# Gelu written back into its PSUM banks, the plain projection accumulated onto it, and the probabilities copied by VectorE

## The edit

There are three PSUM slots for the convolution instead of two, and no banks for the plain projection. Gelu reads a slot and writes its result back into it; the plain projection of the tile is then accumulated onto it by TensorE (`add_plain`, one tile later in TensorE's order), and one VectorE pass adds the slot to x and sums (`add_x`). A slot is free for the next convolution when that pass is done (`y_done`). So that Gelu's result and the projection have one scale, the batch norm's scale and bias are folded into the weights at set-up. The copies of the transposed probabilities go from ScalarE to VectorE, the squares stand at other places of ScalarE's order, and VectorE's order within a block is new. The set-up of the weights changes a little (not shown in full).

```diff
@@ -433,16 +414,28 @@
 
                 h, s = divmod(n, STRIPS)
                 y0 = row_half * HROWS
+                dst = conv_ps[:, n % SLOTS, row_half, :]
                 for dx in range(3):
-                    nc.tensor.matmul(conv_ps[:, n % 2, row_half, :], Wt[:, h * PASSES + dx, :],
+                    nc.tensor.matmul(dst, Wt[:, h * PASSES + dx, :],
                                      T[:, k % 2, 1 + y0:1 + y0 + HROWS, 1 + s * COLS + dx:1 + s * COLS + dx + COLS],
                                      start=dx == 0, stop=False)
                 if n == 0:
                     until(pe, low_in[k % 2][row_half], 48 * (RING // 2 * i + k // 2 + 1))
                 shifted = Tlow[:, k % 2, :].rearrange("p (y x) -> p y x", x=TW)
-                return nc.tensor.matmul(conv_ps[:, n % 2, row_half, :], Wt[:, h * PASSES + LOW, :],
+                return nc.tensor.matmul(dst, Wt[:, h * PASSES + LOW, :],
                                         shifted[:, y0:y0 + HROWS, 1 + s * COLS:1 + s * COLS + COLS],
                                         start=False, stop=True)
+
+            def add_plain(k, n, at):
+
+                h, s = divmod(n, STRIPS)
+                until(pe, gelu_done, at + 1)
+                for row_half in range(2):
+                    y0 = row_half * HROWS
+                    last = nc.tensor.matmul(conv_ps[:, n % SLOTS, row_half, :], Wt[:, h * PASSES + PLAIN, :],
+                                            T[:, k % 2, y0:y0 + HROWS, 2 + s * COLS:2 + s * COLS + COLS],
+                                            start=False, stop=True, skip_group_check=True)
+                last.then_inc(out_done, 1)
 
 
             for m in range(2):
@@ -459,49 +452,47 @@
             def body(i):
                 for k in range(RING):
                     t, kb, m, mk = RING * i + k, k % BLOCKS, RING * i + k + 2, (k + 2) % RING
-                    image_ended = kb == 0 and not (isinstance(t, int) and t == 0)
+                    first = isinstance(t, int) and t == 0
+                    image_ended = kb == 0 and not first
                     for n in range(TILES):
-                        h, s = divmod(n, STRIPS)
                         at = TILES * t + n
                         if n == 0:
                             until(pe, t2_copied, T2G * t + 2)
-                        if n != 1:
-                            until(pe, gelu_done, at - 1)
-                            conv_half(i, k, n, 0)
-                        if n == 0:
+                            until(pe, y_done, at - 2)
+                            conv_half(i, k, 0, 0)
                             if fronted(m) and not late(k):
                                 logits(m, i + (k + 2) // RING, mk, 0)
                             turn_probs(t, kb, T2G - 1)
-
-                            until(pe, gelu_done, at)
+                            if not first:
+                                add_plain((k - 1) % RING, TILES - 1, at - 1)
+                            until(pe, y_done, at - 1)
                             conv_half(i, k, 1, 0)
                             if fronted(t + 1):
                                 turn_probs(t + 1, (k + 1) % BLOCKS, 0)
                             until(pe, t2_copied, T2G * (t + 1))
+                        elif n > 1:
+                            until(pe, y_done, at - 2)
+                            if n == 2 and image_ended:
+                                until(pe, group_copied, 2 * i + k // BLOCKS)
+                            conv_half(i, k, n, 0)
                         if n == 1 and fronted(m) and late(k):
                             logits(m, i + (k + 2) // RING, mk, 0)
                         if n == 2 + late(k) and fronted(m):
                             turn_logits(m, 1)
                         conv_half(i, k, n, 1).then_inc(conv_done, 1)
-                        until(pe, out_added, at)
                         if n == 1 and image_ended:
                             group_means(2 * i + k // BLOCKS - 1)
-                            until(pe, group_copied, 2 * i + k // BLOCKS)
-                        for row_half in range(2):
-                            last = nc.tensor.matmul(
-                                out_ps[:, row_half, :], Wt[:, h * PASSES + PLAIN, :],
-                                T[:, k % 2, 1 + row_half * HROWS:1 + (row_half + 1) * HROWS, 2 + s * COLS:2 + s * COLS + COLS],
-                                start=True, stop=True)
-                        last.then_inc(out_done, 1)
                         if n == late(k) and fronted(m):
                             turn_logits(m, 0)
                         if n == 1 + late(k) and fronted(m):
                             logits(m, i + (k + 2) // RING, mk, 1)
                         if n < 3 and fronted(t + 1):
                             turn_probs(t + 1, (k + 1) % BLOCKS, n + 1)
+                        if n > 0:
+                            add_plain(k, n - 1, at - 1)
 
             passes(pe, body)
-            pe.wait_ge(out_added, TILES * LAST)
+            add_plain(RING - 1, TILES - 1, TILES * LAST - 1)
             group_means(B - 1)
 
 
...
@@ -523,15 +514,6 @@
             def exponent(m):
                 act.wait_ge(sub_done, 2 * m + 2)
                 nc.scalar.activation(E[:, :, :], E[:, :, :], ACT.Exp).then_inc(exp_done, 1)
-
-            def copy_probs(t, buf, g):
-                if g == 0:
-                    until(act, out_done, TILES * (t - 1))
-                act.wait_ge(t2_done, T2G * t + g + 1)
-                first, rows = GROUPS[g]
-                nc.scalar.activation(T[:, buf, first + 1:first + 1 + rows, 2:2 + W],
-                                     tr16[:, 0:rows * W].rearrange("p (y x) -> p y x", x=W), ACT.Copy)\
-                    .then_inc(t2_copied, 1)
 
             def shift_probs(t, buf, part):
 
@@ -555,9 +537,7 @@
 
 
 
-            SQUARES = [{3: (0,), 4: (1,), 5: (2,)},
-                       {0: (-3,), 1: (-2,), 2: (-1, 0), 4: (1,), 5: (2,)},
-                       {0: (-3,), 1: (-2, -1), 3: (0,), 4: (1, 2), 5: (3,)}]
+            SQUARES = {0: (-2, -1), 2: (0,), 3: (1,), 4: (2,), 5: (3,)}
 
             def squares(k, t, tiles):
                 for n in tiles:
@@ -567,36 +547,28 @@
             exponent(0)
             take_pos(2)
             exponent(1)
-            for g in range(T2G - 1):
-                copy_probs(0, 0, g)
-                if g in (1, 3):
-                    shift_probs(0, 0, g // 2)
+            for part in range(2):
+                shift_probs(0, 0, part)
 
             def body(i):
                 for k in range(RING):
                     t = RING * i + k
-                    image_ended = k % BLOCKS == 0 and not (isinstance(t, int) and t == 0)
                     for n in range(TILES):
                         h = n // STRIPS
                         at = TILES * t + n
                         if n == 0:
-                            copy_probs(t, k % 2, T2G - 1)
-                        if n < T2G - 1 and fronted(t + 1):
-                            copy_probs(t + 1, (k + 1) % 2, n)
-                        if n == 0 and image_ended:
-                            squares(k, t, (-2, -1))
+                            squares(k, t, SQUARES[0])
                         act.wait_ge(conv_done, at + 1)
-                        until(act, y_done, at - 1)
-                        nc.scalar.activation(G[:, n % 2, :], conv_ps[:, n % 2, :, :].rearrange("p a b -> p (a b)"),
-                                             ACT.Gelu, bias=gb[:, h:h + 1], scale=gs[:, h:h + 1])\
-                            .then_inc(gelu_done, 1)
+                        whole = conv_ps[:, n % SLOTS, :, :].rearrange("p a b -> p (a b)")
+                        nc.scalar.activation(whole, whole, ACT.Gelu, scale=gs[:, h:h + 1]).then_inc(gelu_done, 1)
                         if n in (1, 3) and fronted(t + 1):
                             shift_probs(t + 1, (k + 1) % 2, n // 2)
                         if n == 2 + late(k) and fronted(t + 2):
                             exponent(t + 2)
 
                             nc.scalar.activation(warm[:, :], neghalf[:, :], ACT.Gelu)
-                        squares(k, t, SQUARES[k % BLOCKS].get(n, ()))
+                        if n > 0:
+                            squares(k, t, SQUARES.get(n, ()))
 
             passes(act, body)
             for n in (4, 5):
...
@@ -766,25 +748,24 @@
                 z = z_rows(kb)
                 nc.vector.tensor_copy(z[:, :, 2, :], z[:, :, 0, :]).then_inc(probs_ready, 1)
 
-            def add_out(k, n, at):
+            def copy_probs(t, buf, g):
+
+                if g == 0:
+                    until(dve, out_done, TILES * (t - 1))
+                dve.wait_ge(t2_done, T2G * t + g + 1)
+                first, rows = GROUPS[g]
+                nc.vector.tensor_copy(T[:, buf, first + 1:first + 1 + rows, 2:2 + W],
```

(138 more changed lines are left out.)

## The program it belongs to

```python
xp = x + pos
q = jnp.einsum('bchw,dc->bhwd', xp, q_w) + q_b
k = prototypes[0] @ k_w.T + k_b
v = prototypes[0] @ v_w.T + v_b
attn = softmax(jnp.einsum('bnc,pc->bnp', q, k) * scale, axis=-1)
out = jnp.einsum('bnp,pc->bnc', attn, v)
out = jnp.einsum('bchw,dc->bdhw', out, out_w) + out_b
dw = conv_general_dilated(out, dw_w, 'SAME', feature_group_count=c)   # 3x3
bn = (dw - bn_mean) * inv + bn_b
out = out + gelu(bn, approximate=False)
y = out + x
# group norm of y: 8 groups of 32 channels, over the whole image
return (y - mu) * rsqrt(var + EPS) * gn_g + gn_b
```

## Baseline

| what | value |
| --- | --- |
| time, median of 3 runs | 1339.9 us (1334.93 to 1343.68) |
| span of the profiled execution | 1331.2 us |
| busy: TensorE / VectorE / ScalarE / GpSimd | 1062.4 / 1053.3 / 951.1 / 494.0 us |
| share of the span | 80% / 79% / 71% / 37% |
| granted TensorE clock, mean | 0.935 |
| VectorE's pass over the plain projection (L774): all 288, and one | 368.2 us, 1278 ns |
| one VectorE position add (L715) | 553 ns |
| one VectorE maximum (L723) and its subtraction (L726) | 416 ns and 420 ns |
| one Square (L552) and its accumulator read | 1051 ns and 189 ns |
| one Gelu (L590) | 1197 ns |
| TensorE convolution half, from one to the next | 0.95 us |

### Its profile

One profiled execution on the slowest core, in us unless ns is written; L12 is line 12 of the kernel. 1 busy time (PEld: TensorE's weight loads), 2 busy tenths in 40 slices (PEclk: granted clock), 3 DMA queues, 4 the chain that ended last, 5 costly groups with the idle time before them and its releaser, 6 DMA issues.

```text
span 1331.2 us, 21705 instructions
## 1 busy us (share of the span) xinstructions
PE 1062.4 (80%) x7038; PEld 449.3 (34%) x7038; DVE 1053.3 (79%) x1541; ACT 951.1 (71%) x1295; POOL 494.0 (37%) x322
## 2 busy tenths in 40 slices
PE   5688798887879887787877879888787987888770
PEld 5433343333333333332333333333333433333320
DVE  2488888878978886878868888887888788888880
ACT  0188687786868776687766868778686877868680
POOL 2000714508071440905308072440807145080716
PEclk9899899898989988999989999989998998989995
DMA  9460693939669393774929659393965929396436
GB/s 350 155 252 15 219 373 109 391 107 349 243 231 360 106 382 114 290 302 145 392 70 346 247 213 378 106 382 117 350 240 209 382 96 381 129 349 243 183 121 284
DMA packets 66804, 323.22 MB, mean 243 GB/s; under 512 B 11424, under 2 KB 12704, under 8 KB 66464
## 3 DMA queue, kind: packets, MB, share of 16 engines
q1 hardware_dynamic: 57504, 307.42, 59.8%
q10 hardware_dynamic: 9216, 14.76, 5.2%
HBM read 156.40 MB, written 150.99 MB: 231 GB/s over the span
## 4 chain that ended last, share of the span: by engine, by line
issue 63%; POOL 32%; POOLq 4%
POOL ring L314 32%; POOLq L302 4%; POOL Tlow L281 0%; POOLq L80 0%; POOL G L279 0%; POOL bnw L292 0%; POOLq L318 0%; POOL ring L277 0%; POOL bnw L289 0%; POOL bnw L294 0%; POOL T L285 0%; POOL Z L282 0%; POOL T L286 0%; POOL A L278 0%; POOL Z L283 0%
## 5 line engine op out<-in xcount | busy, mean ns | idle before, releaser
L437 PE MATMUL conv_ps<-T,Wt 128*128 128x512 f16 x1728 | 527.7, 415 | 72.8 <-ACT G L590 68.1
L774 DVE SCALAR_TENSOR_TENSOR ring<-out_ps,osc,ring 128x1024 f32<-128x1024 f32 x288 | 368.2, 1278 | 116.6 <-PE out_ps L491 115.9
L314 POOL TENSOR_SCALAR ring<-ring,aff 128x1536 f32<-128x1536 f32 x192 | 439.7, 2305 | 2.8 <-issue 2.8
L590 ACT ACTIVATE G<-conv_ps,gb,gs 128x1024 f32<-128x1024 f32 x288 | 344.8, 1197 | 102.4 <-DVE ring L785 53.5
L785 DVE SCALAR_TENSOR_TENSOR ring<-G,ring 128x1024 f32<-128x1024 f32 x288 | 382.9, 1341 | 0.0
L552 ACT ACTIVATE junk<-ring 128x1024 bf16<-128x1024 f32 x288 | 302.6, 1051 | 92.7 <-issue 78.9
L304 POOL TENSOR_TENSOR aff<-gst 128x2 f32<-128x2 f32 x16 | 3.1, 194 | 812.5 <-DVE gst L799 812.5
L491 PE MATMUL out_ps<-T,Wt 128*128 128x512 f16 x576 | 188.5, 410 | 99.8 <-DVE ring L774 91.5
L437 PEld LDWEIGHTS conv_ps<-T,Wt 128*128 128x128 f16 x1728 | 153.8, 100 | 279.5 <-ACT G L590 96.8
L443 PE MATMUL conv_ps<-Tlow,Wt 128*128 128x512 f16 x576 | 239.1, 415 | 0.0
L532 ACT ACTIVATE T<-tr_ps 128x768 f16<-128x768 f16 (+3 forms) x240 | 165.0, 687 | 86.2 <-PE tr_ps L423 79.2
(11 more groups left out here) (86 smaller groups left out, 532.4 us busy)
## 6 DMA issues: line engine op xcount, KB each, us to landing
ring<-in_x SPq DMA_DIRECT2D x192, 768.0 KB, 7.7
out<-ring SPq DMA_DIRECT2D x192, 768.0 KB, 5.5
Tlow<-T ACTq DMA_DIRECT2D x288, 50.0 KB, 4.5
ring<-in_pos SPq DMA_DIRECT2D x1, 4096.0 KB, 15.1
ring<-in_kwT SPq DMA_DIRECT2D x1, 256.0 KB, 2.9
ring<-in_vwT SPq DMA_DIRECT2D x1, 256.0 KB, 3.1
ring<-in_qw SPq DMA_DIRECT2D x1, 256.0 KB, 3.8
ring<-in_owT SPq DMA_DIRECT2D x1, 256.0 KB, 4.3
```

What stands on the lines that cost most here:

```text
L314: nc.gpsimd.tensor_scalar(at_u, at_u, aff[:, 2, h:h + 1], aff[:, 4, h:h + 1], ALU.mult, ALU.add).then_inc(norm_done, 1)
L437: nc.tensor.matmul(conv_ps[:, n % 2, row_half, :], Wt[:, h * PASSES + dx, :], T[:, k % 2, 1 + y0:1 + y0 + HROWS, 1 + s * COLS + dx:1 + s * ...
L590: nc.scalar.activation(G[:, n % 2, :], conv_ps[:, n % 2, :, :].rearrange("p a b -> p (a b)"), ACT.Gelu, bias=gb[:, h:h + 1], scale=gs[:, h ...
L774: nc.vector.scalar_tensor_tensor(out=v, in0=out_ps[:, :, :].rearrange("p a (y x) -> p (a y) x", x=COLS), scalar=osc[:, h:h + 1], in1=v, op ...
```

## Measured

The kernel now needs 2.6% more time.

The changed kernel takes 1371.4 us (median of 3 runs, 1369.95 to 1372.3) against 1339.9: a ratio of 1.0258, 95% interval 1.0198 to 1.0319. It is slower by 2.6%, some 31 us.

The account below looks back on a forecast made before the run. TensorE was taken to set the pace, held up by the engines it feeds. Its 20.5 us of work plus 6.9 of waits gave 27.4 us a block, about 65 us more over 48 blocks: 1400 us, range 1290 to 1470.

Parts of the forecast that it names:

- TensorE sets the pace and the order of waits decides: Where the change acts, TensorE sets the pace; VectorE and ScalarE end with spare time, and the new order is longer.
- the waits of before: In the stretch shown, TensorE waited 59.8 us for VectorE and 45.9 for Gelu, some 3.4 us a block.
- First term: In each block, the second logits on TensorE wait for a copy and the maximum, about 0.8 us.
- Second term: In each block, the second transposes of logits wait for tile 0's x pass, a copy and position add, about 1.8 us.
- Third term: Ahead of tile 3's plain projection, TensorE waits for x pass, maximum, exponential with table loads, square and Gelu, about 3.7 us.
- The sum: Three waits of 6.3 us plus about 0.6 of smaller ones: 27.4 us a block, 1.4 more than now.
- TensorE's own work: In a block of six tiles, 14.3 us for the tiles and some 6 for logits and transposes, about 20.5 us.
- The strongest way to the other side: TensorE runs ahead, old waits go, about 3 us of new ones come a block: about 1215 us; faster had chance 0.22.

## Looking back

### Why the prediction held, and which of its terms were off

The change made the kernel slower by 2.6%, 1371.4 us against 1339.9; 1400 us had been forecast (1290 to 1470), slower likeliest, for longer waits of TensorE. The main cause is the order in which it put VectorE's small softmax pieces: the second position add of a block stands behind the x pass of tile 0 (tile 1 in the middle block of an image). That pass waits for the plain projection, which itself follows Gelu and which TensorE does one tile later, behind all its other work there; and TensorE needs the result of the add half a tile after that. In the kernel before, the add stood behind the passes of earlier tiles too, but the projection did not wait for Gelu, and TensorE waited only 9.5 us for the add in all. Moving that one instruction ahead of the x pass, with all else of the change kept, gave 1292.79 us, 0.972 of the kernel before (0.9672 to 0.9767) where the change had 1.0258, and TensorE's wait of 59.4 us for it was gone. The prediction had named this wait, as the second of three.

- That TensorE sets the pace and the order of waits decides, not the engines' load: held. VectorE's busy time fell from 1053.3 to 790.1 us and ScalarE's from 951.1 to 773.3, and the time rose. TensorE's waits, set-up left out, went from 221 to 251 us.
- That the waits of before (for VectorE to empty the projection's banks and for Gelu, 159.6 us in the whole span) would go, but dearer ones come: held. Of the new ones, 117.4 us are for Gelu ahead of the projection, 59.4 for the position add, 25.4 for the maximum, 18.1 for a slot.
- First term, the second logits waiting for a copy and the maximum, put at 0.8 us a block (its own summands, 0.8 + 0.85 - 0.95, give 0.7): measured 0.55 (25.4 us over 46 blocks), mostly as 0.57 or 0.77 us in two of three blocks. The copy takes 0.55 us on VectorE; the 0.8 was ScalarE's.
- Second term, the second transposes waiting for x pass, copy and position add, 1.8 us a block: measured 1.3 (59.4 us over 46 blocks), 1.42 in one block's timeline. The mechanism was right; the copy (0.50 us there, where 0.8 was taken) and the x pass (1.22, where 1.35 was taken) were taken too long.
- Third term, the wait for Gelu behind the exponential, 3.7 us a block, is the step that was mis-sized: measured 2.55 (117.4 us over 46 blocks). The prediction put the maximum behind the x pass at the head of the chain and then added two table loads, an exponential, a square and a Gelu. But the first table load needs no data and ran ahead of the wait, right behind the Gelu before (it began at 641.08 us, 0.01 after that Gelu's end, while the subtraction of the maximum ended at 642.76); the exponential waited for the maximum only 15.0 us in all. With the maximum put ahead of the x pass alone, the wait for Gelu fell by just 15.4 us (117.4 to 102.0; time 1342.09 us, ratio 1.0048; most of the rest of that gain is TensorE's busy time, 18 us less at a clock of 0.936, for a reason not shown). What holds that Gelu, in large part, is ScalarE's own row of work (4.8 us from one Gelu's end to the next one's start): with the squares moved out of it alone, the wait fell to 80.0, and the ratio to 1.0042.
- The sum, 1.4 us a block more, 65 us: measured 31.5 us, 0.66 a block. That it came so near is in part luck, for two errors of opposite sign stand behind it. TensorE's waits, expected at 6.9 us a block, were 5.2 (251 us over 48 blocks). TensorE's own work, put at 20.5 us a block, was about 21.4 before the change already (an estimate: 26 us a block, less 221 us of waits over 48 blocks).
- The strongest way to the other side, three banks and the missing pass letting TensorE run ahead to about 1215 us: the structure allows nearly that. With position add, squares and maximum moved in their engines' order, and Gelu, projection, slots and copies as the change has them, the kernel took 1240.5 us, 0.9352 of the one before. So the new way of a tile through its banks is not what cost time; the order around it was. The same moves were not tried on the kernel before. There is little for them to win there, which is argued and not shown: TensorE waited 9.5 us for the position add and 11.9 for the maximum, and no square stood between the exponential and the next Gelu.
- The copies: with them back on ScalarE the kernel was slower still, 1379.54 us, ratio 1.0394. Their move to VectorE was worth some 1.4%, close to the noise (1.0341 to 1.0447 against the change's 1.0198 to 1.0319).

The clock has a share in the difference, of a smaller size. TensorE's busy time rose by 10 of the 38 us of span, at a mean granted clock of 0.919 after 0.935. It is not the main cause: with the position add moved, 69 us of the span went at a mean clock of 0.921, 53 of them waits. What is left open is the part of the wait for Gelu in every third block, the middle one of an image. There TensorE waited 2.7 to 4.2 us, in the others 2.02 to 2.05, and the three DMA issues of the shifted rows stand on ScalarE between a Gelu and the table load (from 669.37 us they took 3.16 us, and the load began at 672.65). Ahead of these loads ScalarE stood idle for 22.7 us in 15 blocks; before the change it was 15.1. Moving the issues was not tried.

### What to carry to other kernels

When an operation is made to wait for a later event (here the x pass for a projection that itself follows Gelu), go through everything that stands behind it in its engine's order: what another engine needs soon, and whose inputs are long there, belongs ahead of it. Taking work from engines that do not set the pace gained nothing by itself here, until the order fitted it: one instruction's place was worth 5.4%, more than the loss of the whole change. When a chain with a table load is added up, look where the load starts: it may run ahead of the data that the next operation waits for.

### What the runs showed of the hardware

- A VectorE pass with both inputs in SBUF was slowed beside GpSimd's work, one with an input in PSUM was not. Before, the pass that added G took 1215 ns in the median, 1354 in the mean of the middle of the run and up to 2520. The 81 of these passes that ran almost wholly beside GpSimd's normalisation took 1632 ns in the mean, the 200 that ran clear of it 1214. The two passes with an input in PSUM, the one over the plain projection before and the x pass after, took 1262 to 1286 and 1202 to 1226 in all 288 each. GpSimd gained as well: its normalisation took 2305 ns in the mean before and 1708 after, with medians of 1628 and 1627. The Trainium skill, "GPSIMD Engine Reference", Specifications, names contention with VectorE instructions that have two SBUF inputs; the traces agree.
- The copy of 128x768 f16 from PSUM took 554 ns on VectorE and 797 on ScalarE.
- A table load took 1283 ns, and no time of its own stood around it: Gelu ended at 641.07 us and the load began at 641.08; the exponential ended at 643.42 and the load behind it began at 643.44. The Trainium skill, "ScalarE: Activation LUTs", What ACT_TABLE_LOAD costs, gives 1283 ns as well and about 1380 more for a drain; the trace agrees with the load and shows no such drain.
- Pauses of TensorE were followed by a lower granted clock in some cases, and so cost more than their length there; after the wait of 2.05 us that ended at 647.01 us the clock stayed at 1.00. One such case, in the changed kernel, 566 to 576 us (columns: the stretch, its length, then busy time of TensorE, its weight loads, VectorE, ScalarE, GpSimd; granted clock, DMA share, GB/s):

```profile
566.00:568.00 2.00, 0.63 (x2) 0.11 (x2) 2.00 (x2) 1.29 (x3) 2.00 (x2) 0.97 1.04 283
568.00:570.00 2.00, 1.13 (x3) 0.42 (x4) 1.97 (x4) 2.00 (x4) 2.00 (x2) 0.50 0.94 350
570.00:572.00 2.00, 2.00 (x6) 0.73 (x5) 2.00 (x2) 0.90 (x2) 2.00 (x2) 0.50 1.05 316
572.00:574.00 2.00, 2.00 (x7) 0.63 (x5) 1.12 (x3) 1.50 (x2) 2.00 (x2) 0.50 0.99 335
574.00:576.00 2.00, 2.00 (x10) 0.79 (x9) 1.31 (x4) 1.80 (x4) 2.00 (x2) 0.82 1.03 424
```

TensorE had waited 2.03 us for Gelu and 1.18 for a slot; then the clock stood at 0.50, 1.2 GHz, from 568 to 574 us, the last 4 of them full of work, and three matmuls of the convolution took 1.46 to 1.49 us instead of 0.87. With all three moves the mean clock was 0.947 and the same matmuls kept TensorE busy for 1034.4 us instead of 1072.4.
